# Softmax shifts written straight from a minimum, one norm operand moved, and new orders of the pieces on four engines

## The diff under test

The operation that takes the maximum of a row of scores now multiplies the sum of score and mask by minus the softmax scale and takes the minimum, from a start of 3.0e38. Its result is the shift itself, so the scaling instruction on VectorE and the semaphore step before it are gone in all 8 softmaxes of layer 0 and the 12 of layers 1 and 2. The values that the exponential reads are already scaled and negated, and it takes them with scale -1.0. The test for rows with no neighbour compares the shift instead of the maximum. In the norms, GpSimd's first instruction is now the variance plus epsilon, and the negated mean comes second. The orders of the pieces on GpSimd, ScalarE, VectorE and TensorE are new; the DMA queue's order is as before. The order tables are cut to their first lines here, and to the last ones of TensorE.

```diff
 AX = mybir.AxisListType
 
 MASKED = -1e30
-LOWEST = -3.0e38
+HIGHEST = 3.0e38
 LN_EPS = 1e-5
 COUNT_EPS = 1e-8
 
...
     "pool":
-        "root1:0 x_plus_bo:0 root1:1 x_plus_bo:1 root1:2 probs0:0 root1:3 split_hi:4 probs1:0 split_hi:5 split_hi:6 "
...
+        "root1:0 x_plus_bo:0 root1:1 x_plus_bo:1 root1:2 probs0:0 probs1:0 root1:3 split_hi:4 split_hi:5 probs0:1 "
...
     "act":
-        "edges:0 nxT:0 q:0 k:0 edges:1 nxT:1 exps0:0 q:1 k:1 split_hi:2 split_hi:3 nxT:2 exps1:0 probT_act0:0 "
-        "split_hi:0 split_hi:1 probT_act1:0 exps0:1 att:0 exps1:1 q:2 k:2 probT_act0:1 probT_act1:1 exps0:2 att:1 "
...
+        "edges:0 nxT:0 q:0 k:0 edges:1 nxT:1 exps0:0 q:1 exps1:0 split_hi:2 split_hi:3 split_hi:0 k:1 split_hi:1 "
+        "probT_act0:0 nxT:2 probT_act1:0 exps0:1 att:0 exps1:1 q:2 k:2 probT_act0:1 probT_act1:1 exps0:2 att:1 n2T:0 "
...
     "dve":
-        "stats1:0 apply1:0 edge_bias:0 stats1:1 apply1:1 peaks0:0 v:0 stats1:2 apply1:2 peaks1:0 stats1:3 shares0:0 "
-        "edge_bias:1 split_lo:2 split_lo:3 nx_split:2 probT_dve0:0 v:1 shares1:0 peaks0:1 split_lo:0 probT_dve1:0 "
-        "peaks1:1 split_lo:1 apply1:3 shares0:1 split_lo:4 x1:0 shares1:1 probT_dve0:1 peaks0:2 apply2:0 probT_dve1:1 "
...
-        "mean0:3 oT_lo:2 mean1:3 mean2:3 mean3:3 stats_3:1 gated_nh:2 oT_lo:3 n_before_tanh:2 kept:2 blend:2 "
-        "gated_nh:3 stats_3:2 n_before_tanh:3 kept:3 blend:3 stats_3:3 result:3 ",
+        "stats1:0 apply1:0 edge_bias:0 stats1:1 apply1:1 peaks0:0 v:0 stats1:2 peaks1:0 apply1:2 edge_bias:1 stats1:3 "
+        "shares0:0 split_lo:2 split_lo:3 split_lo:0 probT_dve0:0 shares1:0 peaks0:1 nx_split:2 probT_dve1:0 v:1 "
+        "peaks1:1 apply1:3 shares0:1 split_lo:1 split_lo:4 shares1:1 x1:0 probT_dve0:1 peaks0:2 apply2:0 probT_dve1:1 "
...
+        "blend:2 gated_nh:3 stats_3:2 n_before_tanh:3 kept:3 blend:3 stats_3:3 result:3 ",
     "pe":
-        "warm:0 warm:2 nx_turned:0 warm:1 q:0 k:0 warm:3 scores:0 nx_turned:1 v:0 q:1 k:1 fuse:0 fuse:1 nx_turned:2 "
-        "v:1 probs_turned0:0 scores:1 probs_turned1:0 q:2 attend:0 wo:0 k:2 probs_turned0:1 scores:2 probs_turned1:1 "
-        "v:2 n2_turned:0 attend:1 nx_turned:3 wo:1 up0:0 v:3 q:3 probs_turned0:2 up1:0 k:3 up2:0 down0:0 up3:0 "
...
-        "out_turned:3 z:2 ni:2 r_h:3 r_o:3 nh:3 new_turned:2 z:3 ni:3 new_turned:3 ",
+        "warm:0 nx_turned:0 warm:2 warm:1 q:0 k:0 v:0 scores:0 warm:3 nx_turned:1 q:1 k:1 fuse:0 fuse:1 v:1 "
+        "probs_turned0:0 scores:1 nx_turned:2 probs_turned1:0 attend:0 q:2 wo:0 k:2 probs_turned0:1 scores:2 "
+        "probs_turned1:1 v:2 n2_turned:0 attend:1 nx_turned:3 wo:1 up0:0 q:3 k:3 probs_turned0:2 up1:0 v:3 up2:0 "
...
+        "ni:2 r_h:3 r_o:3 nh:3 new_turned:2 z:3 ni:3 new_turned:3 ",
...
             def reciprocal_root(mv_done, norm, done, g, with_offset, now):
                 mv, var, neg, rstd, offset = (t[:, g.group] for t in norm)
                 pool.wait_ge(mv_done, now)
+                pool.tensor_scalar(var, mv[:, :, 1], LN_EPS, None, ALU.add).then_inc(pool_step, 1)
                 if with_offset:
                     pool.tensor_scalar(neg, mv[:, :, 0], -1.0, None, ALU.mult)
-                pool.tensor_scalar(var, mv[:, :, 1], LN_EPS, None, ALU.add).then_inc(pool_step, 1)
                 pool.wait_ge(pool_step, own.next())
                 last = pool.tensor_tensor(rstd, var, power[:, :], ALU.pow)
                 if with_offset:
...
             def exps(b):
                 def piece(g):
                     act.wait_ge(ev["shift"], two(g, b))
-                    peak, shift, total, share = (t[:, g.group, b, :] for t in soft_e)
+                    shift, total, share = (t[:, g.group, b, :] for t in soft_e)
                     for h in range(HEADS):
                         p_ = prob[:, b, h, :]
-                        last = act.activation(p_, p_, ACT.Exp, bias=shift[:, h:h + 1], scale=att_scale, accum_out=total[:, h:h + 1])
+                        last = act.activation(p_, p_, ACT.Exp, bias=shift[:, h:h + 1], scale=-1.0, accum_out=total[:, h:h + 1])
                     last.then_inc(ev["exp"], 1)
                 return piece
 
...
                 def piece(g):
                     a = Layer(n, g)
                     act.wait_ge(a["shift"], a.now)
-                    peak, shift, total, inv, share = (t[:, g.group, :] for t in a.soft)
+                    shift, total, inv, share = (t[:, g.group, :] for t in a.soft)
                     for b in range(PAIR):
                         last = act.activation(a.prob[:, b, :], a.prob[:, b, :], ACT.Exp, bias=shift[:, b:b + 1],
-                                              scale=score_scale[n], accum_out=total[:, b:b + 1])
+                                              scale=-1.0, accum_out=total[:, b:b + 1])
                     last.then_inc(a["exp"], 1)
                 return piece
 
...
                     dve.wait_ge(ev["scores"], g.now)
                     dve.wait_ge(ev["edge_bias_done"], min(g.now, 2))
                     wait(dve, ev["probT_psum"], two(g, b) - 2)
-                    peak, shift, total, share = (t[:, g.group, b, :] for t in soft_e)
+                    shift, total, share = (t[:, g.group, b, :] for t in soft_e)
+
                     for h in range(HEADS):
                         last = dve.tensor_tensor_reduce(prob[:, b, h, :], score_of(b, h), edge_bias_b[:, g.group, b, :],
-                                                        1.0, LOWEST, ALU.add, ALU.max, peak[:, h:h + 1])
-                    last.then_inc(dve_step, 1)
-                    dve.wait_ge(dve_step, own.next())
-                    dve.tensor_scalar(shift, peak, -att_scale, None, ALU.mult).then_inc(ev["shift"], 1)
+                                                        -att_scale, HIGHEST, ALU.add, ALU.min, shift[:, h:h + 1])
+                    last.then_inc(ev["shift"], 1)
                 return piece
 
             def shares(b):
                 def piece(g):
                     dve.wait_ge(ev["exp"], two(g, b))
-                    peak, shift, total, share = (t[:, g.group, b, :] for t in soft_e)
+                    shift, total, share = (t[:, g.group, b, :] for t in soft_e)
                     dve.reciprocal(share, total).then_inc(ev["share"], 1)
                 return piece
 
...
                     a = Layer(n, g)
                     dve.wait_ge(a["scores"], a.now)
                     dve.wait_ge(ev["mask_done"], min(g.now, 2))
-                    peak, shift, total, inv, share = (t[:, g.group, :] for t in a.soft)
+                    shift, total, inv, share = (t[:, g.group, :] for t in a.soft)
                     for b in range(PAIR):
                         last = dve.tensor_tensor_reduce(a.prob[:, b, :], bank[a.base][:, b * P:(b + 1) * P], att_mask[:, g.group, b, :],
-                                                        1.0, LOWEST, ALU.add, ALU.max, peak[:, b:b + 1])
-                    last.then_inc(dve_step, 1)
-                    dve.wait_ge(dve_step, own.next())
-                    dve.tensor_scalar(shift, peak, -score_scale[n], None, ALU.mult).then_inc(a["shift"], 1)
+                                                        -score_scale[n], HIGHEST, ALU.add, ALU.min, shift[:, b:b + 1])
+                    last.then_inc(a["shift"], 1)
                 return piece
 
             def shares_of(n):
                 def piece(g):
                     a = Layer(n, g)
                     dve.wait_ge(a["exp"], a.now)
-                    peak, shift, total, inv, share = (t[:, g.group, :] for t in a.soft)
+                    shift, total, inv, share = (t[:, g.group, :] for t in a.soft)
                     if n == 2:
                         dve.reciprocal(share, total).then_inc(dve_step, 1)
                         share_step[n, g.group] = own.next()
...
                     dve.wait_ge(dve_step, share_step[n, g.group])
                     if n > 0:
                         dve.wait_ge(a["x_done"], a.before)
-                    share = a.soft[4][:, g.group, :]
+                    share = a.soft[3][:, g.group, :]
                     for b in range(PAIR):
                         last = dve.scalar_tensor_tensor(out=X[:, g.group, b, :], in0=bank[a.base][:, b * D:(b + 1) * D],
                                                         scalar=share[:, b:b + 1], in1=X[:, g.group, b, :], op0=ALU.mult, op1=ALU.add)
```

More of the change, by code:

```diff
@@ L262, in wg @@
             return part(GATE + which // 2, (which % 2) * 512 + c * D + m * P)
-        soft_e = [sb(n + "_e", [P, groups, PAIR, HEADS]) for n in ("peak", "shift", "total", "share")]
-        soft = [[sb(f"{n}_{i}", [P, groups, PAIR]) for n in ("peak", "shift", "total", "inv", "share")] for i in range(3)]
+        soft_e = [sb(n + "_e", [P, groups, PAIR, HEADS]) for n in ("shift", "total", "share")]
+        soft = [[sb(f"{n}_{i}", [P, groups, PAIR]) for n in ("shift", "total", "inv", "share")] for i in range(3)]
```

(4 more changed lines are left out.)

## The program it belongs to

```python
# layer 0, 8 heads of 32; scores and edge bias, then an MLP of 1024
bias = where(adj > 0, 0.1 * edge * adj, -inf)
attn = softmax(einsum('bhqd,bhkd->bhqk', q, k) / sqrt(32) + bias)
x1 = x + attn_out @ wo + bo
x = x1 + gelu(ln(x1) @ w1 + b1) @ w2 + b2
# layer 1, twice
s = where(adj == 0, -1e10, q @ k.T / sqrt(128))
attn = where(adj == 0, 0.0, softmax(s))
x = ln(x + (attn @ x) @ Wc.T)
# layer 2
sc = where(adj == 0, -inf, (x @ Wq) @ (x @ Wk).T / sqrt(256))
x = ln(x + softmax(sc) @ (x @ Wv) @ Wo + bo)
# layer 3: mean of the neighbours under each of 4 labels, a linear layer, a gated unit, ln
```

## Where the time went without the edit

| | |
|---|---|
| time, median of 3 runs | 277.63 us (277.05 to 277.72) |
| span of the profiled execution, slowest core | 259.9 us |
| spans of the 8 cores | 257.6 to 259.9 us |
| TensorE (PE) busy | 240.9 us, 93% |
| VectorE (DVE) busy | 196.5 us, 76% |
| ScalarE (ACT) busy | 155.3 us, 60% |
| GpSimd (POOL) busy | 138.6 us, 53% |
| mean granted TensorE clock of the 8 cores | 0.976 to 0.985 |

### Profiler output for the unedited kernel

How to read it: one execution, slowest core, us unless ns; L and a number is a source line. 1 busy time by engine, 2 the same in 40 slices (tenths; PEclk the granted TensorE clock), 3 DMA queues, 4 the chain that set the end, 5 groups by cost and what they waited for, 6 DMA issues and landing times.

```text
span 259.9 us, 5321 instructions; the slowest of 8 cores (257.6 to 259.9 us)
## 1 busy us (share of the span) xinstructions
PE 240.9 (93%) x1960; PEld 226.5 (87%) x1960; DVE 196.5 (76%) x568; ACT 155.3 (60%) x410; POOL 138.6 (53%) x168
## 2 busy tenths in 40 slices
PE   7979788899999999999999999999999999999950
PEld 7868667799999899999999899899999998899940
DVE  2157996999889897896796598878978478894744
ACT  1357878895339978768946556664453447343540
POOL 2231977452238473780645999869682580206464
PEclk9999979999999999999999999999999999999995
DMA  5888940000230000200001500000000000000112
GB/s 95 218 220 274 309 167 0 3 0 4 54 112 1 3 0 11 74 3 0 0 4 42 203 0 1 3 0 0 3 0 3 0 1 3 0 1 3 40 40 81
DMA packets 6873, 12.81 MB, mean 49 GB/s; under 512 B 576, under 2 KB 4672, under 8 KB 6720
## 3 DMA queue, kind: packets, MB, share of 16 engines
q1 hardware_dynamic: 6848, 12.48, 16.1%
HBM read 11.43 MB, written 1.05 MB: 48 GB/s over the span
## 4 chain that ended last, share of the span: by engine, by line
PE 68%; ACT 8%; DVE 8%; POOL 6%; DMA 5%; issue 2%; SPq 1%; POOLq 0%; DVEq 0%; ACTq 0%
PE bank L1113 16%; PE bank L1115 15%; PE bank L1114 15%; PE bank L1107 14%; PE bank L1102 4%; ACT prob L645 4%; DMA adj_in<-in_adj 2%; DMA X<-in_x 2%; POOL prob L515 1%; PE bank L1232 1%; DVE hid_lo L806 1%; POOL maskT L559 1%; DVE prob L896 1%; PE bank L1220 1%; ACT L645 1%
## 5 line engine op out<-in xcount | busy, mean ns | idle before, releaser
L515 POOL TENSOR_TENSOR prob<-prob,share_e 128x1024 f32<-128x1024 f32 x8 | 16.7, 2082 | 23.1 <-DVE share_e L907 23.1
L645 ACT ACTIVATE prob<-prob,shift_e 128x128 f32<-128x128 f32 x64 | 24.8, 393 | 0.3 <-DVE shift_e L900 0.2
L790 DVE BATCH_NORM_STATS2 stats<-X 128x6 f32<-128x256 f32 x46 | 17.3, 418 | 9.2 <-DMA X<-in_x 4.8
L488 POOL TENSOR_SCALAR neg<-mv 128x2 f32<-128x2 f32 x15 | 4.0, 264 | 36.2 <-DVE mv L794 35.8
L714 ACT ACTIVATE X<-X,offset,rstd 128x256 f32<-128x256 f32 x30 | 16.3, 594 | 9.5 <-POOL offset L495 9.5
L667 ACT ACTIVATE hid_lo_full<-bank,cols 128x256 f32<-128x256 f32 x32 | 13.4, 470 | 14.1 <-PE bank L1115 13.9
L1113 PE MATMUL bank<-xT_hi,w_lo 128*128 128x256 f32 x64 | 19.4, 302 | 0.1
L524 POOL TENSOR_TENSOR X<-X,rows 128x512 f32<-128x512 f32 x11 | 15.3, 1392 | 6.6 <-PE bank L1102 4.2
L1113 PE MATMUL bank<-n2T_hi,w_lo 128*128 128x256 f32 x64 | 18.7, 292 | 0.0
L1113 PE MATMUL bank<-w_hi,hid_lo 128*128 128x256 f32 x64 | 18.6, 290 | 0.0
L1115 PE MATMUL bank<-xT_hi,w_hi 128*128 128x256 f32 x64 | 18.4, 288 | 0.0
(11 more groups left out here) (176 smaller groups left out, 934.1 us busy)
## 6 DMA issues: line engine op xcount, KB each, us to landing
w_lo_full<-in_w SPq DMA_DIRECT2D x11, 512.0 KB, 5.6
first_raw<-in_w SPq DMA_DIRECT2D x2, 512.0 KB, 5.9
w_hi_full<-in_w SPq DMA_DIRECT2D x2, 512.0 KB, 6.9
rows<-in_rows SPq DMA_DIRECT2D x1, 1024.0 KB, 8.0
out_rows<-X SPq DMA_DIRECT2D x4, 256.0 KB, 2.2
X<-in_x SPq DMA_DIRECT2D x2, 256.0 KB, 4.4
X<-in_x SPq DMA_DIRECT2D x1, 512.0 KB, 6.2
adj_in<-in_adjT SPq DMA_DIRECT2D x1, 512.0 KB, 5.5
```

Of the source, the lines that this page charges most:

```text
L515: pool.tensor_tensor(p_, p_, share.unsqueeze(2).broadcast_to([P, HEADS, P]), ALU.mult).then_inc(ev["prob"], 1)
L645: last = act.activation(p_, p_, ACT.Exp, bias=shift[:, h:h + 1], scale=att_scale, accum_out=total[:, h:h + 1])
L790: last = dve.bn_stats(stats[:, b, :], X[:, g.group, b, :] if source is None else source[:, b, :])
```

## Expected

The prediction took TensorE to bound the kernel, with savings only in its idle or lower-clock time. Its terms, 0.9 + 0.1 + 0.4 = 1.4 us saved, gave 276.2 us, with a range of 274.2 to 278.2 us.

## Timing with the edit

| | before | after |
|---|---|---|
| time, median | 277.68 us (277.05 to 278.11, 4 runs) | 283.42 us (282.81 to 283.87, 4 runs) |
| span of the profiled execution, slowest core | 259.9 us | 281.8 us, in a run of 283.87 us |
| TensorE busy | 240.9 us | 260.7 us |
| VectorE busy | 196.5 us | 188.5 us |
| TensorE clock of the profiled cores | 0.976 to 0.985 | 0.872 to 0.883 |

What follows compares the result with a forecast made beforehand.

Steps and rivals of the forecast that it cites:

- TensorE sets the end: From about 40 us until shortly before the last norms TensorE hardly pauses; only its idle or lower-clock time can be saved.
- the removed scaling is nearly worthless: The dropped VectorE scaling is short, 0.17 us, and shortens the path only where TensorE waits for a shift, once.
- a wait for a shift: The one place where TensorE waits for a shift, for 0.9 us; 0.4 us of it was counted as gained.
- The head: First part of the kernel, where new orders were to give 0.9 us at a turning and 0.1 us before wo:0.
- a turning of probabilities 0.9 us earlier: Second turning of probabilities, after a 2.49 us stall: reciprocal expected near 30.5, turning near 32.6, gaining 0.9 us.
- a wait for the attention output filled: With attend:0 ahead of q:2, q:2 fills the 0.8 us in which wo:0 waited; a tenth of that was counted.
- the small term: The 0.1 us for q:2 filling the wait before wo:0, kept small because q:2 was late for its own operand before.
- the sign: The change was forecast to be faster, by 1.4 us; chance of faster by over 0.3% was 0.62.
- Elsewhere the new order neither gives nor takes much: Outside the head's turning and attention output, the new order was taken to change little; no term in the sum.
- this danger: Saturated middle: a piece ahead of its operand stalls TensorE two or three times for a microsecond, about 279.0 us; slower: 0.15.

## Looking back

### Why the prediction was wrong

The main cause of the slowdown is one piece of VectorE's new list. The piece masks:1, the adjacency's last reader on VectorE, moved from 67.9 to 91.7 us. The DMA queue held the transposed adjacency and weight chunk 10 back for it; GpSimd stood 11.0 us before that chunk, with the last scaling of layer 0 behind it, and TensorE stood 3.52 us and then ran about 6 us at a granted clock of 0.50. With that piece alone put back early the changed kernel took 279.49 us instead of 283.42; with only GpSimd's cast of the chunk moved behind the scaling it took 280.19; with only masks:1 moved 12 us later in the kernel before, that one went from 277.38 to 285.49 us. The cause is shown from both sides, and its share is 3.6 to 3.9 of 5.7 us.

Step by step:

- That TensorE sets the end, and that only its idle time and its lower clock can be won or lost, held. Both parts of the loss are of that kind.
- That the removed scaling is nearly worthless held more strongly than forecast. 0.4 us were counted for a wait for a shift that took 0.85 us before; with the minimum form, the moved norm operand and the old lists it was still 0.65 us at full clock, 0.2 us less, and that kernel took 277.26 us beside 277.38.
- The head was expected to give 1.0 us: a turning of probabilities 0.9 us earlier, and a wait for the attention output filled. The reciprocal came at 30.82 and the turning at 33.04 (30.5 and 32.6 were forecast), after a wait of 0.89 us instead of 2.49. (The 2.49 us were the largest stall of the head; the largest of the kernel was 3.18 us, before the last norms, and stayed.) But the time wasn't won. TensorE's piece v:0 had moved ahead: it filled the 1.34 us that the kernel before waited at the turning nx_turned:1, and left 1.20 us before q:1 unfilled. Taking attend:0 ahead of q:2 was counted as a tenth of a microsecond gained. It took q:2 out of the gap in which ScalarE copies the turned probabilities, so TensorE waited 0.83 us before attend:0, where it had not waited, and another 0.43 us before the output projection instead of 0.82. The reason given for the small term, that q:2 was late for its own operand, doesn't show in the trace before, where no wait stands before q:2. With the new lists for the first 50 us alone and the minimum form, the kernel took 277.87 us beside 277.34 for the kernel before. The mistake was to follow one stall and not the pieces that had been taken out of other gaps to cure it.
- The step that turned the sign was "Elsewhere the new order neither gives nor takes much". It came from the full 49.88 of 50 us in the middle of the kernel. That number says that the old lists leave no gap there; it doesn't say that new lists can't open one. The saturated middle had only losses to offer, and it was put into the sum at nothing. In its place the runs showed a loss of 5.7 us: 3.6 to 3.9 us by the late masks:1, and 2.1 us that stayed when it was early. The sign would have been wrong without that piece too. The prediction named this danger (a piece ahead of its operand, 279.0 us) with a chance of 0.15, but as stalls of a microsecond, and it didn't follow the pieces that release a load. The old kernel's trace had the warning: GpSimd waited 9.1 us for chunk 10, which was loaded as soon as masks:1 was done, and TensorE didn't notice only because the scalings behind it weren't due yet.
- The price of a stall was left out too. Core 1 waited 1.30 us at the same place and stayed at 0.81; core 0 waited 3.52 us and lost an estimated 2.3 us more to the 0.50 clock, worked out from 6 us at 0.50 instead of 0.81. The six cores that waited between 1.78 and 3.23 us fell to 0.50 too, but in the head of the kernel before three of eight cores kept 1.00 through waits of 2.47 to 2.65 us. The Trainium skill, "TensorE: Matmul & The Clock Gate", Part 1, describes the 1.2 GHz state as the default that activity releases; by that rule, the trace agrees, with 0.50 around and after the seven longer waits and 0.81 kept after the shortest one.

What stays open are 2.1 us. With masks:1 early the new lists still lose that much. At full clock the profile shows four more waits there of 0.40, 0.71, 0.82 and 1.20 us, the last two at 161 and 170 us, where the kernel before has none. But the slowest cores had the lower clock, and there the picture is another one: 0.52 and 0.55 us near 75 us, 0.30 us at 177 and 1.18 us at 186 us on core 4, while the kernel with the new lists in the first 50 us alone, at the same clock, has only 0.96 us at 185 us. So about 1.1 of 1.6 us of longer waiting lies near 75 us, and about 0.5 us of the time stands in the kernel with the new head already (277.87 beside 277.34 us). That these waits are the rest is argued from the traces and not shown: no run took them away alone, and the kernel that had the old lists from layer 2 of the first group on took 281.61 us, with a new stall of 1.87 us where the two lists meet.

### What to carry to other kernels

Where every engine takes a fixed list, a new order must be checked first for the pieces that free a buffer for a load: follow each such piece through the DMA queue to the engine that stands at the arrival, and to what stands behind it there. An engine that is busy 49.88 of 50 us has next to nothing to win from a new order there and can only lose. A long wait of TensorE can cost more than its length (here an estimated 2.3 us on top of 3.52), since the clock after it may be lower, and a stall on one core of eight is enough. And the waits that count are those on the cores that set the time: look at the profile at their clock.

### What was unexpected of the hardware

- Beside 0.50 and 1.00, the granted clock stood at 0.81 for long stretches. All eight cores of the changed kernel's profile show it from about 24 to 183 us; from 200 to 260 us they show 1.00. The kernel before was profiled at 0.98 in the mean. The Trainium skill, "TensorE: Matmul & The Clock Gate", Part 1, describes a limiter that takes a whole die to 13/16 of 2.4 GHz once three of its cores run dense matmuls, and holds it while the load lasts; 13/16 is the 0.81 of the trace. Two things differ in the traces, and there the measurement decides: the 0.81 ended while TensorE stayed busy (20.00 of 20 us between 200 and 220 us at 1.00), and it came by pairs of cores and not by dies: in the profile with masks:1 early, cores 4 and 5 had 0.88 in the mean (277.2 and 277.1 us) while cores 6 and 7 of the same die had 0.987 and 0.985 (261.8 and 261.6 us). In all runs of this case cores 0 and 1, 2 and 3, 4 and 5, and 6 and 7 had like mean clocks.
- That clock is worth more than any change tried here, about 16 us against 8.1 at most. Nearly every run of the kernel before took about 277.4 us and one 261.34 us; with the minimum form alone the same gap showed, 277.26 and 261.15 us. A profile at the one clock can't be subtracted from a profile at the other.
